# Mamba-2 block with a routed low-rank layer: the order of the last two steps is changed, and fillers around the router

**Profiler page.** How to read it: one execution, slowest core, us unless ns; L and a number is a source line. 1 busy time by engine, 2 the same in 40 slices (tenths; PEclk the granted TensorE clock), 3 DMA queues, 4 the chain that set the end, 5 groups by cost and what they waited for, 6 DMA issues and landing times.

```text
span 594.2 us, 10289 instructions; the slowest of 8 cores (590.1 to 594.2 us)
## 1 busy us (share of the span) xinstructions
PE 574.8 (97%) x3620; PEld 495.3 (83%) x3620; DVE 443.9 (75%) x695; ACT 477.6 (80%) x784; POOL 379.6 (64%) x264
## 2 busy tenths in 40 slices
PE   7999899999999999999999999999999999999885
PEld 7788788888888888888888888888888888888673
DVE  5877767689676977689676977779666967777865
ACT  4789888896889788896889888896889878889502
POOL 3335657787577657797577657796577657775520
PEclk9999999999999999999999999999999999999888
DMA  7775746576477645765666955567456645750000
GB/s 171 232 196 168 177 130 169 146 145 171 135 139 149 184 115 155 148 150 173 124 166 186 219 139 152 135 166 160 152 145 138 163 141 139 162 125 2 1 0 35
DMA packets 27730, 84.70 MB, mean 143 GB/s; under 512 B 3616, under 2 KB 4640, under 8 KB 27552
## 3 DMA queue, kind: packets, MB, share of 16 engines
q1 hardware_dynamic: 27680, 84.06, 56.6%
HBM read 83.26 MB, written 0.79 MB: 141 GB/s over the span
## 4 chain that ended last, share of the span: by engine, by line
POOL 50%; issue 36%; PE 5%; ACT 4%; DVE 2%; DMA 2%; SPq 0%; POOLq 0%; DVEq 0%; ACTq 0%
POOL Wc L1591 16%; POOL y L1621 8%; POOL y L1618 8%; POOL gT L1633 7%; POOL xw L1601 5%; POOL ssq L1642 5%; DMA raw<-in_wc 2%; PE pA L473 1%; POOL rv L1613 1%; PE pO L572 1%; ACT Wc L906 1%; DVE conv_b L1176 1%; PE pY L729 1%; PE pA L701 0%; PE pI L729 0%
## 5 line engine op out<-in xcount | busy, mean ns | idle before, releaser
L473 PE MATMUL pA<-xT,Wc 128*128 128x256 f32 (+2 forms) x1692 | 320.4, 342 | 2.0 <-DVE Wc L1163 1.1
L473 PEld LDWEIGHTS pA<-xT,Wc 128*128 128x128 f32 x1692 | 261.7, 188 | 41.5 <-issue 5.8
L1591 POOL TENSOR_TENSOR Wc<-raw,Wc 128x1024 fp32r<-128x1024 f32 x70 | 167.6, 2400 | 144.7 <-ACT Wc L906 133.0
L1176 DVE SCALAR_TENSOR_TENSOR conv<-pA,par,conv 128x511 f32<-128x511 f32 x186 | 137.6, 746 | 9.4 <-ACT conv L850 4.9
L1148 DVE SCALAR_TENSOR_TENSOR Wo<-raw,par,Wo 128x512 fp32r<-128x512 f32 x64 | 62.4, 1012 | 61.5 <-ACT Wo L925 61.5
L572 PE MATMUL pO<-Wo,gT 128*128 128x512 f32 x372 | 95.9, 407 | 2.7 <-POOL gT L1633 2.4
L850 ACT ACTIVATE conv<-pA,par 128x512 f32<-128x512 f32 x62 | 47.9, 774 | 52.7 <-PE pA L473 52.7
L572 PEld LDWEIGHTS pO<-Wo,gT 128*128 128x128 f32 x372 | 69.0, 192 | 17.6 <-issue 3.1
L885 ACT ACTIVATE S<-S,neg 128x128 f32<-128x128 f32 x256 | 78.0, 390 | 0.0
L1204 DVE TENSOR_TENSOR S<-S,Gm 128x1024 f32<-128x1024 f32 x32 | 48.6, 1519 | 35.9 <-ACT S L891 35.9
L906 ACT ACTIVATE Wc<-raw 128x1024 fp32r<-128x1024 f32 x71 | 73.7, 1048 | 0.0
(11 more groups left out here) (196 smaller groups left out, 700.5 us busy)
## 6 DMA issues: line engine op xcount, KB each, us to landing
raw<-in_wc SPq DMA_DIRECT2D x71, 512.0 KB, 5.3
raw<-in_wo SPq DMA_DIRECT2D x32, 512.0 KB, 5.6
S<-scratch_cum SPq DMA_DIRECT2D x32, 512.0 KB, 6.8
ecb<-scratch_ec SPq DMA_DIRECT2D x64, 128.0 KB, 6.6
xin<-in_x SPq DMA_DIRECT2D x4, 256.0 KB, 4.2
base<-in_base SPq DMA_DIRECT2D x1, 1024.0 KB, 8.8
raw<-in_wc SPq DMA_DIRECT2D x2, 256.0 KB, 9.2
out<-acc SPq DMA_DIRECT2D x2, 256.0 KB, 2.1
```

What stands on the lines that cost most here:

```text
L473: mm = pe.matmul(dst, Wc[:, w % NW, wl, part, k, :], xT[:, xl, k, first:end], start=(m == 0), stop=(m == 3 * KT - 1))
L1176: ins = dve.scalar_tensor_tensor(out=dst[:, skip:], in0=bank_of[kind, q][:, halo + skip - s:halo + width - s], scalar=tap_of(kind, q, TAPS ...
L1591: pool.tensor_tensor(Wc[:, w % NW, 1, :, :, :].rearrange("p t k c -> p (t k c)"), raw[:, n % NRAW, :, :].rearrange("p t c -> p (t c)"), Wc ...
```

**Old kernel.**

- time, median of 3 runs: 595.73 us (595.69 to 595.82)
- the profiled execution's own time: 595.89 us
- span of its slowest core (core 4): 594.2 us
- spans of the 8 cores: 592.4, 592.5, 590.1, 590.4, 594.2, 592.1, 591.9, 592.0 us
- mean granted TensorE clock of the 8 cores: 0.995, 0.994, 0.998, 0.998, 0.990, 0.994, 0.994, 0.994
- TensorE busy: 574.8 us, 97%
- VectorE, ScalarE, GpSimd busy: 75%, 80%, 64%

**Task.**

```python
def attn(x):                                  # x: (4, 512, 512), normalized rows
    proj = x @ in_proj_w.T                    # gate 8192 | xBC 8192 + 2*8*128 | dt 128
    xBC = silu(conv1d(xBC, 4 taps) + conv_b)  # x: 128 heads of 64, B, C: 8 groups of 128
    y = ssd(x, -exp(A_log), B, C, D, softplus(dt + dt_bias))
    g = y * silu(gate)
    g = g * rsqrt(mean(g * g over a group of 1024) + eps) * norm_w
    return g @ out_w.T                        # 8192 -> 512

def ffn(x):                                   # x: normalized rows
    w, sel = top_k(x @ gate_w.T, 2)           # 8 experts
    lora = sum over the 2 experts of softmax(w) * (x @ A[e].T) @ B[e]
    return x @ base_w.T + base_b + 2 * lora

x = x + layernorm(attn(layernorm(x)))
x = x + layernorm(ffn(layernorm(x)))
```

**Patch.**

- ScalarE, steps 30 and 31: the gate's silu goes ahead of the squares of step 29; the two copies of the base weights, and then the high part and the squares of step 30's tile, go ahead of the copy of the last state (copy_prev).
- GpSimd: the addition of the squares of step 29 goes from ahead of the gating of step 30's tile to behind its low part.
- The squares of step 30 have a buffer of their own (sq_before).
- VectorE: in step 31 the skip terms and the gating go ahead of the advance of the state; the first half's last tile goes ahead of one low part of output weights (lo_o); the low part of the base weights is made in two pieces, one of them behind the mean of squares; norm_f(1) goes ahead of pick(0).
- TensorE: the last sums of squares (8 matmuls of one column) go ahead of all 12 products of the last tile, which are made bank by bank; the fillers before the first turn are 14 instead of 12; 3 fillers are put between turn_f(0) and route(0); turn_f(1) goes ahead of expert_base(0, 0, 1).
- The end: subtract the mean, then one instruction multiplies by the root and adds x, in place of one that does both of the first and one that adds.

```diff
@@ -46,7 +46,7 @@
 
 SOFT = 6
 
-WARM_FIRST, WARM_GAP, WARM_LAST = 8, 4, 12
+WARM_FIRST, WARM_GAP, WARM_LAST, WARM_TURN = 8, 4, 14, 3
 
 
 def layer(nc, a, dr, out):
@@ -121,6 +121,7 @@
         base_b = conv_b[:, :]
 
         sq_last = conv[:, (ND - 1) % 2, 0, :]
+        sq_before = conv[:, (ND - 1) % 2, 1, :]
         base_slots = [Wc[:, w % NW, :, :, :, :].rearrange("p l t k c -> p (l t k c)")
                       for w in (GROUPS * WPG - NW, GROUPS * WPG - NW + 1)]
         eidx = sb("eidx", [P, E])
@@ -626,7 +627,7 @@
                     for c in range(BC):
                         for j in range(2):
                             mm = pe.matmul(bank_of["q", g][:, c:c + 1],
-                                           (ssq[:, :], sq[:, :], sq_last)[part][:, (j * BC + c) * P:(j * BC + c + 1) * P],
+                                           (ssq[:, :], sq_before, sq_last)[part][:, (j * BC + c) * P:(j * BC + c + 1) * P],
                                            ones[:, 0:1], start=(part == 0 and c == 0 and j == 0),
                                            stop=(part == 2 and c == BC - 1 and j == 1))
                     if part == 2:
@@ -724,7 +725,7 @@
                     if wl == 0:
                         pe.wait_ge(base_hi, 2)
                     else:
-                        pe.wait_ge(base_lo, 1)
+                        pe.wait_ge(base_lo, 2)
                     for k in range(KT):
                         pe.matmul(bank_of["ff", n][:, :], xT[:, xl, k, n * P:(n + 1) * P],
                                   base_slots[wl][:, k * HID:(k + 1) * HID], start=False, stop=False)
@@ -809,22 +810,21 @@
                         sum_squares(done_by(k))
                 sum_squares_last(0)
                 sum_squares_last(1)
-                output_last(0, 0, 0)
-                output_last(1, 0, 0)
-                output_last(0, 1, 0)
                 sum_squares_last(2)
-                output_last(0, 0, 1)
-                output_last(1, 1, 0)
-                output_last(1, 0, 1)
+                for c in range(BC):
+                    for gl, wl in ((0, 0), (1, 0), (0, 1)):
+                        output_last(c, gl, wl)
                 expert_bias(0)
                 expert_bias(1)
                 bank_free(("ft", 0))
                 keep_warm(WARM_LAST, bank_of["ft", 0])
                 turn_f(0)
+                bank_free(("ft", 1))
+                keep_warm(WARM_TURN, bank_of["ft", 1])
                 route(0)
                 expert_base(0, 0, 0)
+                turn_f(1)
                 expert_base(0, 0, 1)
-                turn_f(1)
                 expert_base(0, 1, 0)
                 turn_low(0)
                 route(1)
@@ -953,9 +953,9 @@
                             act.wait_ge(item, item_at["q", g - 1] + 1)
                         dst = ssq[:, :]
                     else:
-                        if sums_before(d) > 0:
+                        if sums_before(d) > 0 and d < ND - 2:
                             act.wait_ge(ss_sum, sums_before(d))
-                        dst = sq[:, :]
+                        dst = sq[:, :] if d < ND - 2 else sq_before
                     act.activation(dst, y[:, d % 2, :], ACT.Square, scale=GW ** -0.5).then_inc(squared, 1)
 
                 def square_last():
@@ -1115,16 +1115,16 @@
                 decay(k + 1)
                 silu_x(k + 1)
                 hi(k - 1)
+                silu_gate(k + 1)
                 square(k - 1)
-                silu_gate(k + 1)
                 hi_o(k)
-                k = ND - 1
-                copy_prev(k)
                 hi_base(0)
                 hi_base(1)
+                k = ND - 1
                 hi(k - 1)
+                square(k - 1)
+                copy_prev(k)
                 hi_o(k)
-                square(k - 1)
                 hi_last(0)
                 hi_last(1)
                 square_last()
@@ -1403,10 +1403,12 @@
                 def norm_f(n):
                     f_scale(n, 1, acc[:, n, :], xin[:, PC + n, :]).then_inc(f_norm, 1)
 
-                def lo_base():
-                    dve.wait_ge(base_hi, 2)
-                    dve.tensor_tensor(base_slots[1], base[:, :, :].rearrange("p k o -> p (k o)"),
-                                      base_slots[0].bitcast(F32), ALU.subtract).then_inc(base_lo, 1)
+                def lo_base(part):
+                    dve.wait_ge(base_hi, part + 1)
+                    cols = slice(part * KT // 2 * HID, (part + 1) * KT // 2 * HID)
+                    dve.tensor_tensor(base_slots[1][:, cols],
+                                      base[:, part * KT // 2:(part + 1) * KT // 2, :].rearrange("p k o -> p (k o)"),
+                                      base_slots[0][:, cols].bitcast(F32), ALU.subtract).then_inc(base_lo, 1)
 
                 def lo_f(n):
                     part = slice(n * P, (n + 1) * P)
@@ -1451,11 +1453,17 @@
                     stats(n, 2, bank_of["ff", n][:, :])
                     moments(n, 2)
 
-                def scale_fo(n):
-                    f_scale(n, 2, acc[:, n, :], bank_of["ff", n][:, :]).then_inc(fo_scaled, 1)
-                    dve.wait_ge(fo_scaled, n + 1)
+                def center_fo(n):
+                    dve.wait_ge(f_var, f_index(n, 2))
+                    dve.tensor_scalar(acc[:, n, :], bank_of["ff", n][:, :], f_mv[:, n, 2, 0:1], None, ALU.subtract
+                                      ).then_inc(fo_centered, 1)
+
+                def join_fo(n):
+                    dve.wait_ge(fo_centered, n + 1)
+                    dve.wait_ge(f_rstd, f_index(n, 2))
                     dve.wait_ge(x1_final, n + 1)
-                    dve.tensor_add(acc[:, n, :], acc[:, n, :], xin[:, PC + n, :]).then_inc(f_done, 1)
+                    dve.scalar_tensor_tensor(out=acc[:, n, :], in0=acc[:, n, :], scalar=f_rs[:, n, 2:3],
+                                             in1=xin[:, PC + n, :], op0=ALU.mult, op1=ALU.add).then_inc(f_done, 1)
 
                 dve.memset(eps_t[:, :], EPS)
                 dve.memset(ones[:, :], 1.0).then_inc(consts, 1)
@@ -1543,19 +1551,21 @@
                 scale_x(2 * k + 1)
                 weigh_last()
                 lo_o(2 * k - 2)
-                advance(k)
-                lo_o(2 * k - 1)
                 skip(2 * k)
                 skip(2 * k + 1)
                 gate_skip()
-                for c in range(BC):
-                    fade_last(c)
-                    sum_last(c)
+                advance(k)
+                fade_last(0)
+                sum_last(0)
+                lo_o(2 * k - 1)
+                fade_last(1)
+                sum_last(1)
                 for c in range(BC):
                     lo_last(c)
                     lo_o(NPAIR - 2 + c)
-                lo_base()
+                lo_base(0)
                 mean_squares(GROUPS - 1)
+                lo_base(1)
                 accumulate(GROUPS - 1, 0)
                 stats_f(0)
                 moments(0, 0)
@@ -1570,8 +1580,8 @@
                 stats_1(1)
                 moments(1, 1)
                 lo_f(0)
+                norm_f(1)
                 pick(0)
-                norm_f(1)
                 shift(0)
                 weigh(0)
                 shift(1)
@@ -1579,9 +1589,11 @@
                 pick(1)
                 weigh(1)
                 stats_fo(0)
-                scale_fo(0)
+                center_fo(0)
+                join_fo(0)
                 stats_fo(1)
-                scale_fo(1)
+                center_fo(1)
+                join_fo(1)
 
             @block.gpsimd
             def _(pool):
@@ -1695,7 +1707,10 @@
                     if is_duo(k - 1) and k < ND:
                         if k > 1:
                             lo(k - 1)
-                        sum_squares(k - 1)
+                        if k < ND - 2:
+                            sum_squares(k - 1)
+                        elif k == ND - 1:
+                            sum_squares(k - 2)
                     if is_duo(k + 2):
                         lo_c(w_of("g", k + 2))
                 root(GROUPS - 1)
```

More of the change, by code:

```diff
@@ L172, in layer @@
         (f_stat, f_var, f_step, f_rstd, x1_ok, f_norm, f_xT, f_hi, f_lo, base_hi, base_lo, f_top, gap_ok,
-         f_idx, idx_ok, ex_ok, f_w, low_ok, lowT_ok, exp_there, shift_ok, x1_final, fo_scaled, f_done) = (
+         f_idx, idx_ok, ex_ok, f_w, low_ok, lowT_ok, exp_there, shift_ok, x1_final, fo_centered, f_done) = (
             sem(n) for n in (
                 "f_stat f_var f_step f_rstd x1_ok f_norm f_xT f_hi f_lo base_hi base_lo f_top gap_ok "
-                "f_idx idx_ok ex_ok f_w low_ok lowT_ok exp_there shift_ok x1_final fo_scaled f_done").split())
+                "f_idx idx_ok ex_ok f_w low_ok lowT_ok exp_there shift_ok x1_final fo_centered f_done").split())
         STEPS = range(ND + 1)
```

**Estimate beforehand.** Bound: one chain over the last 40 us, from GpSimd through products and last sums to normalizations and TensorE's list. 1.2 + 1.7 + 1.5 - 1.2 + 1.7 + 0.8 = 5.7 us, taken as 5.2: 590.5 us, range 589.2 to 592.8.

**Outcome.** Run time stayed within half a per cent, down by 0.3%.

The kernel after takes 594.42 us (median) against 595.77 us of the kernel before beside it: ratio 0.997, 95% interval 0.9957 to 0.9983. It is 1.35 us faster; 5.2 us were forecast, and the time lies outside the range of 589.2 to 592.8 us. The profiled execution took 594.81 us, and its eight cores had spans of 591.0 to 592.1 us.

The account below looks back on a forecast made before the run.

Parts of the forecast that it names:

- two falls of the granted clock: TensorE at step 30's products (0.63 over 4.6 us) and the router (0.54 over 3.7 us): mostly avoided, 1.7 us less each.
- The fall at step 30's 12 products would go with a shorter gap: TensorE, step 30's 12 products: a gap of about 1.2 us instead of 2.44 keeps most of the clock, 1.7 us less.
- No new fall would come: TensorE, last 12 products behind 24 one-column matmuls: the forecast sum counted no loss of clock there.
- the way to a slower kernel: 24 one-column matmuls in one stretch slow products and 28 filler instructions by 3.3 us; near 599 us; slower by over 0.2%: 0.02.
- The fall at the router would go: TensorE at the router, granted 0.54 over 3.7 us: fillers should keep most of the clock, 1.7 us less.
- Step 30's products would start 1.2 us earlier: Low part could end 2.8 us earlier; with other inputs in a row on VectorE, the 12 products start 1.2 us earlier.
- The six products put behind the last squares bring 1.5 us, and 1.2 are given back because TensorE's list ahead of the first turn grows: Last squares 1.5 us earlier; all 12 products, bias and 14 fillers make the turn 0.6 us later than its data, returning 1.2.
- The final pass: At the end: the 0.81 us pass on the root's result is made while the root is computed, 0.8 us less.

**Why the prediction was wrong.**

The direction was right and the size was not: 1.35 us came where 5.2 were forecast. **The main cause is TensorE's clock.** The forecast took 3.4 us of its sum from two falls of the granted clock (each from 2.4 to 1.2 GHz for part of a stretch), which it expected to end for the most part. The fall at the router ended, the one at the 12 products of step 30's tile stayed, and the change made a new one in the last 12 products, behind the last sums of squares.

What a fall costs at the end is read from the time between the start of step 31's 16 products of S and xs and the end of the last pass, on all cores of the new order with no other disturbance, in the kernel after, with the one-column matmuls made wide, with fillers ahead of step 30's products, and with both:

| falls of the clock on the core | last pass ends after, us |
|---|---|
| none | 35.7 to 35.8 |
| last products alone, 4.41 to 4.59 us | 36.2 |
| step 30's products alone | 37.3 |
| both | 37.7 to 37.8 |
| last products alone, begun during the sums, 5.47 us | 37.8 |

The slowest core went from 39.9 to 37.7 us, 2.2 us where the forecast's sum had 5.7. Of the 3.5 us that are missing, 1.9 are the clock: 1.5 the fall that stayed, and 0.4 the new one on top of it. The other 1.6 are terms of the sum that were sized wrong or missing, above all those of points 4 and 5.

1. *The fall at step 30's 12 products would go with a shorter gap: failed.* The idle time ahead of them went from 2.44 to 1.82 us, and they took 4.26 to 4.59 us, on seven of eight cores, in place of 3.05. With 7 fillers in the wait, and nothing else changed, they took 3.05 us on all eight, and the time went from 594.0 us (the median of five executions of the kernel after) to 593.0. This is the step that cost most, 1.5 us at the end. A shorter gap was not a closed gap. How many cores fall is no measure of the gap: kernels with the same work up to that point had 7, 7, 4 and 2 of 8, and the kernel before, with the longer gap, 2 of 8. The Trainium skill says in TensorE: Matmul & The Clock Gate (The HAM clock gate) that the activity is looked at in a free-running rhythm, so that the number of slow matmuls at the start of the same kernel differs from run to run. These counts agree in so far as the same instructions fell on some cores and not on others.

2. *No new fall would come: failed, but it cost less, 0.4 us on top of the other.* The change put 24 matmuls of one column in one stretch of 2.6 us. Behind it the last 12 products fell on every core, 4.45 to 5.47 us in place of 3.05; with fillers put ahead of step 30's products they fell on five of eight. With the same 24 matmuls writing 128 columns each, at the same duration (1.95 against 1.93 us for 16), none of eight cores fell; with the stretch broken up by six products, none either. TensorE was busy all through the stretch in the profile, and still its clock went. The forecast named this very stretch as the way to a slower kernel, and gave a slower kernel 2 chances in 100. The fall came, and the slower kernel did not: most of the lost time is hidden, because without the fall TensorE would wait for VectorE at both turns (point 5). The Trainium skill says in the same page and section that the gate watches how busy the array has been and knows two states, 4 or 8 pulses of 8. The trace agrees with the two states: on the core with 5.47 us the granted clock was 0.50 through all of them. That a busy engine is not enough is shown here by the two widths.

Busy time by stretch, kernel after, core 6 (PE, PEld, DVE, ACT, POOL, granted PE clock), over the last 12 products:

```profile
564.00:567.00 3.00, 3.00 (x8) 2.38 (x8) 1.42 (x3) 0.00 (x0) 1.61 (x1) 0.50 0.00 0
567.00:569.50 2.50, 2.50 (x7) 1.96 (x6) 1.56 (x5) 0.00 (x0) 0.74 (x2) 0.50 0.00 0
```

3. *The fall at the router would go: right, but for another reason.* Before, five of eight cores fell there; after, none. The fillers between turn and router are not what did it: without them the router still took 1.17 us on all eight cores, and the time was 594.4 us, against 594.0 with them. The longer work ahead of the turn, the slow last products included, closes the idle second there; which part of it is needed was not tried. This brought 1.6 us on the slowest core, where 1.7 were forecast.

4. *Step 30's products would start 1.2 us earlier: the term was twice too large.* They started 0.64 us earlier. The low part of their tile was early enough (it ended 2.3 us ahead of them); VectorE was the last to be ready. One pass of its row, y plus the part across for 256 columns, took 0.96 us, where the same pass 2 us later took 0.42: it was issued 0.6 us into GpSimd's addition of squares (1.26 us), which the change had moved to just that place, and ended 0.3 us behind it. Before the change the same pass had been as slow, beside GpSimd's low part (557.02 to 558.75 us), but then the products waited for GpSimd and not for VectorE:

```profile
557.98 1.04 DVE L1257 TENSOR_TENSOR y<-y,yi 128x256 f32<-128x256 f32 x1
```

So the pass costs time only now that VectorE is last. Had it taken 0.42 us, the products would have started up to 0.5 us earlier, by an estimate from these rows, which is most of the shortfall. The Trainium skill says in SBUF — State Buffer (SBUF: two separate sides) that GpSimd and a VectorE instruction with two SBUF inputs lock each other out of a shared pair of ports for a whole instruction, if the GpSimd instruction reads SBUF. The trace agrees, since the pass ends just behind GpSimd's instruction both times.

5. *The six products put behind the last squares bring 1.5 us, and 1.2 are given back because TensorE's list ahead of the first turn grows: the net size was near, the reason for the give-back was not, and a later term was missing.* In cores without any fall, in either order, the place brought 1.3 us and 0.9 were given back ahead of the first turn. But TensorE's list did not hold that turn: it waited 0.20 us for VectorE. VectorE took up the sum 2.0 us after the end of the sums in place of 1.1, which is the whole 0.9. (Taken by itself the longer list would give back 0.7, an estimate: 0.9 less the wait.) Another 0.75 us went at the second turn, which was not in the sum: the second turn, now earlier in TensorE's list, waits there 0.5 us for VectorE's normalization. With the fall in the last products, 2.2 us were lost between the sums and the first turn, more than the 2.0 us gained up to there; the second turn then no longer waits. VectorE is late with the sum because of GpSimd's root. The low part of the base weights, split so that half of it stands behind the mean of squares, runs beside that root:

Timeline of the kernel after, core 2:

```profile
565.87 1.22 DVE L1409 TENSOR_TENSOR Wc<-base,Wc 128x1024 fp32r<-128x1024 f32 x1
566.03 1.61 POOL L1625 TENSOR_TENSOR rv<-ss,mhalf 128x2 f32<-128x2 f32 x1 [8.52 <-DVE ss L1284]
```

and of the kernel before, core 4:

```profile
567.68 0.70 POOL L1613 TENSOR_TENSOR rv<-ss,mhalf 128x2 f32<-128x2 f32 x1 [8.94 <-DVE ss L1284]
```

The root of two columns took 1.61 us in place of 0.70: it ended 0.55 us behind the 1.22 us of the VectorE pass, so it waited for that pass by the rule just named. In the kernel after, the slow last products hide this; it counts where their clock is full.

6. *The final pass: right.* It brought 0.75 us, and 0.74 in cores without a fall, where 0.8 were forecast.

With the falls taken away by fillers and wide matmuls, six cores had spans of 588.9 to 590.0 us (two others had a reduced clock of another kind), against 591.0 to 592.1 us of the kernel after: about 2 us are lost to the clock. The old order, with nothing added but fillers, had 590.0 to 591.2 us. So the new order is worth 1.0 us where no clock falls, and on the slowest core (594.2 us) the clock was worth 3 us without any new order. Together that is 4.2 us of span; the change brought half of it.

What stays open: the span of the slowest core fell by about 2 us (594.2 to 592.1 us in the profiled executions), the time by 1.35 us, or 1.7 by the 594.0 us of those five executions. The time was 1.7 us above that span before and 1.7 to 2.7 us after; no record shows what lies between the two. Why the one-column stretch left the clock alone on three of eight cores when fillers stood ahead of step 30's products is open too. Nor was it tried what the change would give with GpSimd's addition or the second half of the base weights in another place; their price was read from the traces alone.

**What to carry to other kernels.**

Before a gain from TensorE's clock is put in a sum, look at every core, not the slowest alone, and close the idle time with matmuls rather than shorten it: fillers alone, in the old order, gave a slowest core of 591.0 to 591.2 us against 591.6 to 592.4 of the reordering. When narrow matmuls are gathered into one stretch, expect that the clock may fall behind it even though the engine shows as busy; here the same matmuls made 128 columns wide cost 0.1 us more and kept it. Price a fall by where the last pass ends and not by the slow instructions: of two falls of 1.5 us each, one cost 1.5 us and the other 0.4. Work moved "off the chain" to GpSimd or VectorE is to be priced with what it runs beside, since a pass of either took over twice as long here when it began beside the other.

**What the hardware showed that was not expected.**

- One-column and 128-column matmuls of this form took the same time (0.95 and 1.05 us for 8, 1.93 and 1.95 us for 16), but only the one-column stretch was followed by a fall of the clock, on 8, 8 and 5 of 8 cores in three kernels.
- A fall of 1.5 us in the last products costs 0.4 to 0.5 us at the end when VectorE is close behind: two falls cost 1.9 us together (37.73 against 35.80 us to the end), not 3.1. A fall that began already during the sums (5.47 us for the products) costs 2.1 us (37.8 against 35.7).
- Cores 6 and 7 were granted 0.81 from about 562 us on, for about 25 us, in one run while cores 4 and 5 of the same die kept 0.997 to 1.000 on average over the span. The Trainium skill, TensorE: Matmul & The Clock Gate (The HAM clock gate), tells of a limit at 13 of 16 pulses (81.2%) that takes the whole die; the level agrees, the whole die does not, and the measurement decides.
